# Sandwich layer with mixture of experts: the last scaling and output product of attention on TensorE and VectorE, and the first expert's weight parts in another order

## The edit

In attention, the last of all units gets an agenda of its own (LAST_UNIT), which has the output product of the pair before ahead of its last turn. For the last half pair the reciprocals aren't written to memory and read back: TensorE multiplies inverseT with a block pattern of ones (spreader, filled by GpSimd once at the start of the stage) into two PSUM banks, and VectorE multiplies outT with those. The last four output products are split in two halves by key head; each query tile has a PSUM bank of its own, the four first halves run before the four second halves, and VectorE adds from these banks. In the experts, the weight parts of block 0 are made in the order w1 and w3 piece by piece, then w2, and the first pieces of w1 and w3 stand ahead of the rows' parts.

```diff
         probsT = sb("probsT", [P, 4, GR * P])
+        spreader = sb("spreader", [UNITS * GR, UNITS * GR, HD])
         outT = sb("outT", [P, 2, 2, S])
...
         rows_added = sem("rows_added")
+        spreader_set = sem("spreader_set")
+        spread_in_psum = sem("spread_in_psum")
         dve_passed = sem("dve_passed")
...
         ]
+        LAST_UNIT = ["rows 3", "invert 1", "turn 0", "inverse 1", "mix 0"]
         PROJECTIONS = ["qa1", "qb1", "k", "qa0", "qb0", "v", "turnv"]
...
         USES = [tuple(step.split()) for unit in AGENDA for step in unit if step.split()[0] in ("proj", "rows", "inverse")]
+        LAST_USES = [tuple(step.split()) for unit in (*AGENDA[:-1], LAST_UNIT) for step in unit if step.split()[0] in ("proj", "rows", "inverse")]
         POOL_STEPS, POOL_STEPS_FIRST = 21, 12
...
 
-            for what, which in (step.split() for step in AGENDA[o]):
-                if skipped(t, (what, which)) or what == "score" and is_last(t) and o == 7:
+            for what, which in (step.split() for step in (LAST_UNIT if is_last(t) and o == 7 else AGENDA[o])):
+                if skipped(t, (what, which)):
                     continue
...
                     load("wq1", t + 2)
-                spread(t, 1)
+                if not is_last(t):
+                    spread(t, 1)
 
...
 
-                before = [u for u in USES[:USES.index(use)] if not skipped(t, u)]
+                uses = LAST_USES if is_last(t) else USES
+                before = [u for u in uses[:uses.index(use)] if not skipped(t, u)]
                 if not before:
...
                 last.then_inc(rows_in_psum, 1)
+
+            def half_rows(u, par):
+
+                for m in range(2):
+                    last = pe.matmul(ps[:, SCORES + u, 0:D], scaledT[:, par, m, u * P:(u + 1) * P],
+                                     wo[:, (PAIRS - 1) * 4 + 2 * par + m, :], start=(par + m == 0), stop=(par + m == 2))
+                if par:
+                    last.then_inc(rows_in_psum, 1)
+
+            def spread_inverse():
+
+                pe.wait_ge(spreader_set, 1)
+                pe.wait_ge(inverse_taken, 2 * ALL)
+                pe.wait_ge(turned_taken[0], ALL * TURNS)
+                pe.wait_ge(turned_taken[1], ALL * TURNS)
+                for m in range(2):
+                    for u in range(UNITS):
+                        n = (2 * u + m) * 2
+                        last = pe.matmul(ps[:, TURN + m, u * P:(u + 1) * P], spreader[:, n:n + 2, :].rearrange("k a p -> k (a p)"), inverseT[:],
+                                         start=True, stop=True)
+                last.then_inc(spread_in_psum, 1)
 
...
             over_pairs(pe, lambda t: [unit(t, o) for o in range(2 * UNITS)])
-            pe.wait_ge(inverse_taken, 2 * ALL)
-            pe.wait_ge(rows_added, (ALL - 1) * UNITS)
+            spread_inverse()
+            pe.wait_ge(exp_done, 32 * ALL)
+            pe.wait_ge(scaled[0], ALL)
             for u in range(UNITS):
-                if u:
-                    pe.wait_ge(rows_added, (ALL - 1) * UNITS + u)
-                rows(ALL, u)
+                half_rows(u, 0)
+            pe.wait_ge(scaled[1], ALL)
+            for u in range(UNITS):
+                half_rows(u, 1)
 
...
             pool.memset(inverse[:], 0.0).then_inc(cleared, 1)
+            pool.tensor_copy(spreader[:], ident[0:UNITS * GR, 0:UNITS * GR].unsqueeze(2).to_broadcast([UNITS * GR, UNITS * GR, HD]))\
+                .then_inc(spreader_set, 1)
 
...
             over_pairs(pool, pair)
-            scale(ALL - 1, 1)
 
...
 
-            def add_rows(t, u):
+            def add_rows(t, u, bank=PROJ):
 
...
                 rows = keep["z"][:, bass.ds((t - 1) // PAIRS * TS + WIDTH[u] - 1, 1), :].rearrange("p t d -> p (t d)")
-                dve.tensor_tensor(rows, rows, ps[:, PROJ, 0:D], ALU.add).then_inc(rows_added, 1)
+                dve.tensor_tensor(rows, rows, ps[:, bank, 0:D], ALU.add).then_inc(rows_added, 1)
 
...
 
+            def scale_last():
+
+                dve.wait_ge(spread_in_psum, 1)
+                dve.wait_ge(mixed_taken, 8 * ALL)
+                dve.wait_ge(rows_in_psum, (ALL - 1) * UNITS)
+                dve.tensor_tensor(scaledT[:, 1], outT[:, 1], ps[:, TURN:TURN + 2, :], ALU.mult).then_inc(scaled[1], 1)
+
             for h in range(GR):
...
             over_pairs(dve, lambda t: [unit(t, o) for o in range(2 * UNITS)])
+            scale_last()
             for u in range(UNITS):
-                add_rows(ALL, u)
+                add_rows(ALL, u, SCORES + u)
 
...
 
-            high_rows(0, 0)
-            for x in W:
-                for c in range(CH):
-                    high_weights(x, 0, 0, c)
+            for c in range(CH):
+                if c == 1:
+                    high_rows(0, 0)
+                high_weights("w1", 0, 0, c)
+                high_weights("w3", 0, 0, c)
+            for c in range(CH):
+                high_weights("w2", 0, 0, c)
             over_blocks(act, step)
...
 
-            low_rows(0, 0)
-            for x in W:
-                for c in range(CH):
-                    low_weights(x, 0, 0, c)
+            for c in range(CH):
+                if c == 1:
+                    low_rows(0, 0)
+                low_weights("w1", 0, 0, c)
+                low_weights("w3", 0, 0, c)
+            for c in range(CH):
+                low_weights("w2", 0, 0, c)
             over_blocks(dve, step)
```

## What the kernel has to compute

```python
def attention(h, wq, wk, wv, wo):
    q = (h @ wq).reshape(b, s, NH, D).transpose(0, 2, 1, 3)
    k = (h @ wk).reshape(b, s, NKV, D).transpose(0, 2, 1, 3)
    v = (h @ wv).reshape(b, s, NKV, D).transpose(0, 2, 1, 3)
    ...
    scores = jnp.where(causal, scores, jnp.finfo(scores.dtype).min)
    attn = jax.nn.softmax(scores, axis=-1)
    out = jnp.einsum('bhqk,bhkd->bhqd', attn, v)
    out = out.transpose(0, 2, 1, 3).reshape(b, s, NH * D)
    return out @ wo

def moe(h, gate_w, w1, w2, w3):
    probs = jax.nn.softmax(t @ gate_w, axis=-1)
    topw, topi = jax.lax.top_k(probs, TOPK)
    ...
    up = jnp.einsum('th,ehf->etf', t, w1)
    gated = jax.nn.relu(up) * jnp.einsum('th,ehf->etf', t, w3)
    down = jnp.einsum('etf,efh->eth', gated, w2)
    out = jnp.einsum('eth,te->th', down, combine)

h = x + attention(rmsnorm(x, ln1_w), wq, wk, wv, wo)
return h + moe(rmsnorm(h, ln2_w), gate_w, w1, w2, w3)
```

## Where the time went without the edit

| What | Value |
| --- | --- |
| time, median of 3 executions | 1423.69 us (1422.8 to 1426.68) |
| profiled execution, its own time | 1422.13 us |
| profiled execution, span of the core | 1420.3 us |
| PE busy | 1270.0 us (89%) |
| ACT, DVE, POOL busy | 847.6, 808.9, 695.3 us |
| granted clock, 880 to 890 us | 0.73 |
| granted clock, 900 to 960 us | 0.50 |
| PE busy in 950 to 960 us | 0.00 us |

### Its profile

One profiled execution on the slowest core, in us unless ns is written; L12 is line 12 of the kernel. 1 busy time (PEld: TensorE's weight loads), 2 busy tenths in 40 slices (PEclk: granted clock), 3 DMA queues, 4 the chain that ended last, 5 costly groups with the idle time before them and its releaser, 6 DMA issues. The chain is left out here.

```text
span 1420.3 us, 29510 instructions
## 1 busy us (share of the span) xinstructions
PE 1270.0 (89%) x8588; PEld 1056.7 (74%) x8588; DVE 808.9 (57%) x2229; ACT 847.6 (60%) x2166; POOL 695.3 (49%) x706
## 2 busy tenths in 40 slices
PE   6965999999999999999999997524999999999990
PEld 3644777777777777777777775424999999999990
DVE  5672555555555454555555553345777777777753
ACT  4563766666666666656666663404666666666653
POOL 4626776767676767676767671071222222222210
PEclk9987999999999999999999998656999999999995
DMA  9913111110111110111010100245676776666624
GB/s 281 292 55 111 39 46 38 37 52 30 41 34 52 30 47 27 52 30 52 22 52 30 37 23 24 66 160 192 206 209 208 211 208 210 211 210 208 210 51 126
DMA packets 131621, 149.88 MB, mean 106 GB/s; under 512 B 7936, under 2 KB 118016, under 8 KB 131584
## 3 DMA queue, kind: packets, MB, share of 16 engines
q1 hardware_dynamic: 123424, 139.18, 31.0%
q0 software_dynamic: 8160, 10.26, 4.2%
HBM read 117.27 MB, written 32.15 MB: 105 GB/s over the span
## 5 line engine op out<-in xcount | busy, mean ns | idle before, releaser
L1126 DVE CUSTOM_DVE_ANT_0 ps<-ps,causal 128x256 f32<-128x256 f32 (+3 forms) x512 | 246.8, 510 | 217.3 <-PE ps L910 209.5
L997 ACT ACTIVATE probs<-ps,shift 128x256 f32<-128x256 f32 (+3 forms) x512 | 266.7, 528 | 136.3 <-DVE shift L1126 128.9
L1568 PE MATMUL ps<-rowsT_high,w_high 128*128 128x256 f32 x736 | 210.3, 286 | 4.5 <-DVE w_low L1690 4.5
L1568 PE MATMUL ps<-rowsT_high,w_low 128*128 128x256 f32 x736 | 208.1, 283 | 0.0
L1568 PE MATMUL ps<-rowsT_low,w_high 128*128 128x256 f32 x736 | 207.7, 282 | 0.0
L1670 POOL DMA_INDIRECT sum_rows<-result,token x46 | 71.8, 1561 | 275.5 <-ACT result L1630 268.5
L909 PE MATMUL ps<-k_high,q_parts 128*128 128x256 f32 (+3 forms) x512 | 182.5, 370 | 4.7 <-POOL q_parts L1075 4.7
L932 PE MATMUL ps<-ident,probs 128*128 128x128 f32 x1280 | 181.6, 276 | 1.0 <-ACT probs L997 0.7
L1690 DVE TENSOR_TENSOR w_low<-w_raw,w_high 128x512 fp32r<-128x512 f32 x276 | 180.5, 683 | 0.0
L942 PE MATMUL ps<-probsT,v 128*64 128x256 f32 x1280 | 166.9, 389 | 0.9 <-DVE probsT L1143 0.5
L932 PEld LDWEIGHTS ps<-ident,probs 128*128 128x128 f32 x1280 | 144.3, 141 | 27.4 <-issue 18.9
(11 more groups left out here) (188 smaller groups left out, 2696.2 us busy)
## 6 DMA issues: line engine op xcount, KB each, us to landing
w_raw<-in_w SPq DMA_DIRECT2D x69, 1024.0 KB, 5.0
slot_rows<-zeros SPq DMA_DIRECT2D x10, 1677.0 KB, 19.0
scales<-row_scales SPq DMA_DIRECT2D x128, 128.0 KB, 3.1
wq_raw<-in_wq SPq DMA_DIRECT2D x32, 256.0 KB, 2.6
rows<-slot_rows SPq DMA_DIRECT2D x23, 258.0 KB, 4.5
wkv_raw<-in_wkv SPq DMA_DIRECT2D x16, 256.0 KB, 2.7
x<-in_x SPq DMA_DIRECT2D x4, 512.0 KB, 6.6
wo<-in_wo SPq DMA_DIRECT2D x1, 2048.0 KB, 9.8
```

The costliest lines, as they stand in the source:

```text
L997: act.activation(probs[:, u % 2, h, 0:n], ps[:, SCORES + h, 0:n], ACT.Exp, bias=shift[:, u % 2, h:h + 1], scale=-1.0, accum_out=total[:, p ...
L1126: dve.tensor_tensor_reduce(bank, bank, causal[:, S - n:S], -float(HD) ** -0.5, -NEG, ALU.add, ALU.min, shift[:, u % 2, h:h + 1]).then_inc( ...
L1568: last = pe.matmul(ps[:, UP + m % 4, at:at + BLK], parts[x][a][:, par, c, m * P:(m + 1) * P], rowsT[b][:, par, c * BLK:(c + 1) * BLK], sta ...
```

## A guess before measuring

Both places were taken as serial stretches with no other engine work, so cuts come off the end. Attention's 9.2 us plus the experts' 1.6 us gave 10.8 us less, hence 1413.0 us, range 1409.5 to 1417.0.

## Measured

The kernel now needs 0.81% less time.

| What | Before | After |
| --- | --- | --- |
| time, median | 1423.24 us (1421.99 to 1426.68) | 1411.55 us (1410.98 to 1413.17) |
| span of the profiled execution | 1420.3 us | 1409.7 us |
| granted clock, 876 to 878 us | 0.50 | 1.00 |

The changed kernel is 0.8% faster: the ratio is 0.9919, with a 95% interval of 0.9902 to 0.9936. By the medians that is 11.7 us, and 10.6 us between the two profiled spans.

A forecast was written before the change was run, and what follows sets the result against it.

The forecast's parts named there:

- VectorE's scaling: Attention's end: under 2 us by estimate, hidden behind the output products' first half of 4.0 us.
- Attention's term: Attention's end after the last mix: the end falls at about 881.5 us instead of 890.8, 9.2 us less.
- The spreading: Attention's end, TensorE: eight products of 128 columns, half the rows' product's width, about 2.0 us.
- GpSimd's first scaling: Attention's end: GpSimd's first scale (2.34 us) ends near 871 us, about when the last mix ends.
- The experts' term: Experts' first block: TensorE could start 3.1 us earlier, at 974.72 us; only half counted, 1.6 us.
- Its premise: Experts, block 1: ScalarE meets the first weight at about 980 us; its load lands no earlier than before, near 982.9.
- The strongest way to the other side: TensorE's clock falls despite shorter idle, 10 us of products take 19, experts' start and fill cancel: 1423 us; same 0.04.
- The fill of the spreader: Start of attention, GpSimd: filling the spreader may cost some tenths of a us.

## Review

### Why the prediction was right, and where its terms were off

The forecast was 1413 us, 10.8 less than before: 9.2 at attention's end and 1.6 at the experts' first block. The changed kernel took 1411.55 us, a ratio of 0.9919 (0.9902 to 0.9936), and its profiled span is 10.6 us shorter.

**The main cause** is attention's end, the stretch from the last mix of the last pair (the product of its probabilities with v) to the last addition into z. It went from 19.85 to 9.55 us, 10.3 of the 10.6. The next stage began that much sooner, and all other stretches together came out 0.3 us shorter. With attention's end alone changed, the experts' parts in the old order, the ratio was 0.9938 (0.9921 to 0.9954). Three things make it up, by the two timelines: TensorE's wait for the reciprocals (6.34 us idle) became 1.9 us of products that spread them, so 4.4 less; the first two of four tiles no longer run at the lower clock (3.75 and 3.78 us against 1.99, so 3.55 less); and the product instructions run without waits between tiles (7.17 us and one addition, where four tiles at the upper clock with their additions and waits take 10.0, so 2.3 less). 4.4, 3.55 and 2.3 are the 10.3, within rounding.

**These three aren't independent, and the forecast's sum had no reason for the clock.** It took all products at the upper clock, and named the fall only as a risk. It did hide VectorE's scaling behind the first halves, and that leaves TensorE no idle time; where an idle time was left in such a kernel, the profiled execution had the lower clock. The stretch from the last mix's end to the last addition took, in the one profiled execution of each kernel, with the ratio of all timed ones to the kernel before beside it:

| Kernel | Stretch, us | Clock during the products | Ratio, all executions |
| --- | --- | --- | --- |
| before: over memory, one bank | 19.85 | lower for two of four tiles | 1 |
| spread by TensorE, one bank, 1.41 us of idle time | 18.69 | lower for three of four | 0.9961 (0.9946 to 0.9977) |
| the same, idle time filled with useless products | 13.33 | upper | 0.9953 (0.9939 to 0.9967) |
| spread by TensorE, halves in four banks, 1.41 us of idle time | 13.88 | lower for more than half of the time | 0.9943 (0.9927 to 0.9958) |
| the change: halves in four banks, no idle time | 9.55 | upper | 0.9919 (0.9902 to 0.9936) |

Adding nothing but a 1.41 us wait to the change made the same 32 instructions take 10.03 us instead of 7.17. Its five executions took 1414.48 to 1415.22 us, all above the four of the change (1410.98 to 1413.17). This is the best evidence for what the clock is worth here, 2.9 us on top of the 1.4.

With the spreading alone and one bank, 1.2 of the 10.3 us were gained in the profiled execution, one of its slower ones, and some 5.5 us by the ratio. With useless products in its gap the stretch was 5.4 us shorter, 5.3 of them from three tiles at the upper clock. But that compares a slow execution with a fast one, and the two ratios' intervals overlap widely: how often the clock falls in that gap isn't known. By the ratios, the halves and banks brought 6.0 us on top of the spreading, where their own saving is 2.3 us. So they were worth more for the order that they allow (first halves under VectorE's scaling) than for their own saving.

The Trainium skill, page "TensorE: Matmul & The Clock Gate", section "Loop structure matters more than you think", says that a copy out of PSUM by VectorE between products doesn't break TensorE's warmth, while a long wait for a DMA does. The 0.5 us waits for VectorE's additions agree: in the kernel with one bank and the gap filled, the granted clock stayed at 1.00 over them. The 6.34 us wait before the change, for a DMA and GpSimd's scaling behind it, agrees too, as the clock was at 0.50 after it. But the 1.41 us wait for VectorE's scaling out of PSUM was followed by 0.50. There the next products didn't follow at once, as they do in the page's sketch; that the wait was for VectorE and not for a DMA didn't keep the clock up.

**Attention's term was 1.1 us too small.** It priced the last products at 0.25 us an instruction, 8.0 us for 32, which is a tile's 1.99 us divided by its eight instructions. In one unbroken run an instruction took 7.17 / 32 = 0.22 us, so this term was 0.8 us too long; the rest is rounding and small differences. The spreading was priced right (2.0 us forecast, 2.05 measured), and VectorE's scaling was indeed hidden (1.22 us). GpSimd's first scaling ended at 871.79 us, not near 871, and still before it was needed at 872.83. Of the four tiles before, all of which the forecast called slow, two ran at the lower clock; its sum used their end, so this changed nothing.

**The experts' term was too large: the half that it counted had no ground.** TensorE started 3.1 us sooner after the rows' turn, as forecast (5.61 to 2.52 us). The forecast then let ScalarE meet the next block's first weight no sooner than before, and counted half of the 3.1 us all the same. Its premise held: that weight was split 10.51 us after the rows' turn, and 10.61 us before the change. ScalarE waited 2.24 us for it, and the clock was late to rise (first relu 5.15 us after the first product instead of 4.50). So 0.43 us were left between the two profiled executions, where 1.6 were forecast; over all traces with either order, 0.3 to 1.3 us. The reading behind the premise was wrong, though: before the change that split stands right behind the first relu, without a wait for its load, so its start doesn't tell when the load landed. The change itself put the loads' issue off, from 5.03 to 5.64 us after the rows' turn, as w1's last piece is now split later.

That the wait is the cause was shown by splitting all of w1 ahead of the rows, which releases its buffer for the next load: the loads were issued 0.24 us before the rows' turn, the 2.24 us wait disappeared and 1.8 us more were kept (24.45 to 22.66 us up to block 0's result). Against the kernel before (24.88) 2.2 of the 3.1 us are then kept, and the other 0.9 are the later rise of the clock (first relu 5.39 us after the first product, not 4.50).

**The strongest way to the other side didn't come**, the clock falling in spite of the shorter idle time. It was a real one: in the profiled executions of two variants with 1.41 us of idle time the clock fell, and in one of them the stretch was only 1.2 us shorter than before. The fill of the spreader, of which some tenths were feared, took 1.03 us of GpSimd's wait for the first weights, and cost none.

### What to carry to other kernels

When a serial tail of products is shortened, look at what it leaves TensorE idle, not only at the sum: an idle time of 1.4 us before the last products cost 2.9 us more by the clock, and work that is there anyway (here the half whose factors come first) should be moved into it. When one stage is made to start sooner, ask which buffer its next load waits for, and free that buffer first. Price a long run of products by the spacing inside a run, not by a short group's duration divided by its count.

### What the runs showed of the hardware

The length of an idle time alone doesn't tell whether the clock falls. After 5.4 us of unbroken products, put into the wait of the kernel before, and 1.98 us of idle time, a tile began at the upper clock and went over to the lower on its way (2.89 us, between 1.99 and 3.78), and the next took 3.78. In the two kernels that had 1.41 us of idle time behind the spreading (products of 16 rows), the lower clock was there about 0.4 us after the last of these products, long before the next one began. So what brought it down there was not the full 1.41 us. This is the one with one bank (stretch in us, its length, PE busy and instructions, granted clock, DMA share, GB/s):

```profile
872.60:872.80 0.20, 0.05 (x1) 1.00 0.00 0
872.80:873.00 0.20, 0.00 (x0) 1.00 0.00 0
873.00:873.50 0.50, 0.00 (x0) 0.50 0.00 0
```

In the changed kernel, where the next products follow the spreading at once, it stayed at 1.00. And when all products of its attention were done at 880.01 us, it stayed at 1.00 for 3.5 us of idle time:

```profile
880.00:882.00 2.00, 0.01 (x1) 1.00 0.04 12
882.00:883.50 1.50, 0.00 (x0) 1.00 0.52 116
```

In the kernel before it was still 1.00 for more than 3 us of a 6.34 us wait:

```profile
870.00:872.00 2.00, 0.91 (x6) 1.00 0.29 86
872.00:874.00 2.00, 0.00 (x0) 1.00 0.59 175
874.00:876.00 2.00, 0.00 (x0) 0.79 0.00 1
876.00:878.00 2.00, 0.76 (x2) 0.50 0.00 0
```

It came back after two tiles at the lower clock in the kernel before and after three in the one with one bank and the shorter gap, both times in the 0.5 us wait behind the last of them; in the change with the gap put in it came back in the midst of the 32 products.

The times of the kernel with spreading and one bank spread widely, 1415.39 to 1421.33 us in nine executions. The gap alone doesn't make that: with the halves and the same gap, five executions lay between 1414.48 and 1415.22 us. What exactly sets off the fall is left open, and so is whether the narrow spreading products count less for the clock than full ones, which these traces suggest and no run tried.
